# Four tiles at once on eight cores: values and masks in the scores' tiling, four rotating banks, one rotary product, a bias column

## The chip, the cores and the metric

The kernel runs as one program on the 8 cores of one Trainium2 chip. The cores do not talk to each other. The metric is the device time in microseconds of the slowest core. Besides the time of repeated runs there is one profiled execution, read on its slowest core.

## The reference

Four sequences of 512 tokens, 128 channels, go through four residual steps, each ended by a layer norm: a linear recurrence over time, six layers of windowed attention with a feed-forward, a full attention with 16 heads and tanh-clamped scores, and a gated channel mix. The six layers are what the change touches:

```python
def local_attention(q, k, v):                  # windows of 32, each sees itself and the one before
    sim = einsum('bhwie,bhwje->bhwij', bq, bk2) * QK_SCALE
    sim = where(mask, -finfo.max, sim)         # causal band; nothing before the sequence
    attn = softmax(sim, -1)
    return einsum('bhwij,bhwje->bhwie', attn, bv2)

def attn_layer(x, Wqkv, qs, ksc, Wo):
    q, k, v = split(x @ Wqkv, 3)               # 16 heads of 64
    q, k = l2norm(q) * qs, l2norm(k) * ksc
    q = q * cos * scale + rotate_half(q) * sin * scale
    k = k * cos * inv + rotate_half(k) * sin * inv
    return local_attention(q, k, v) @ Wo

def ffn_layer(x, g, bln, W1, b1, W2, b2):
    xn = layernorm(x) * g + bln
    a, gate = split(xn @ W1 + b1, 2)           # 341 each
    return a * gelu(gate) @ W2 + b2

for i in range(6):
    x = attn_layer(shift_tokens(x), ...) + x
    x = ffn_layer(shift_tokens(x), ...) + x
```

All data are fp32.

## The kernel before

Two cores share a sequence: both compute recurrence and six layers for all 512 tokens, and each computes the second attention for its half of the queries. The tokens are cut into 4 tiles of 128, so the six layers are 24 slots (`SLOTS`, slot s is tile s % 4 of layer s // 4). Every engine runs the same loop over `p` (L597, L849, L1195, L1307), here called phases: in phase p slot p is projected, slot p-1 is normalised, turned and scored, slot p-2 gets its softmax and weighed values, and slot p-3 its output projection and feed-forward. The order of the stages within a phase is written out by hand for each engine, and an engine does strictly what stands next. All waits are on semaphores.

A slot's stages: `project` (L317) makes six chunks of 512 columns of q (0, 1), k (2, 3) and v (4, 5), in three single-pass products each. ScalarE squares the q and k chunks (`square_chunk`, L683), VectorE multiplies each by the table twice (`rotate`, L961): the cosine product goes into `qk`, the one with swapped halves into `sine`. It sums the squares (`sum_squares`, L973). GpSimd adds sine to qk (`add_sine`, L1268) and scales by the inverse norms (`scale_heads`, L1272). TensorE turns the chunk (`turn`, L327) and ScalarE copies it out (`keep_turned`). `score` (L334) first lays the mask into both banks of `ps_s` by two products with an identity of 128 rows, then adds the scores: for each of 8 head pairs and 4 windows two products in tiles of 64 rows by 32 columns, one for each head of the pair, into the two banks. VectorE takes the maximum (`tops`) and subtracts it (`subtract_tops`), ScalarE takes exponents, TensorE turns the result (`turn_probs`). `weigh` (L361) multiplies it by values. For that, SyncE copies the values of each window into a block-diagonal buffer `v_block` (`block_values`, L239), so that a product of 128 rows by 32 columns with 128 moving columns makes both heads of a pair at once, in the bank `o`. VectorE divides by the sums (`scale_output`, L1013), once for each group of four pairs. TensorE turns the rows (`turn_output`) and projects (`out_projection`). The feed-forward goes through `center`, `variance`, `gates`, `values_of` and `down`. Because the norm's shift is left out of `f_x`, `bias_products` (L404) makes W1 times the shift at the start of a layer, in six products with one column, and `add_bias` (L1027) adds b1.

Each bank of PSUM is claimed in TensorE's order (`claim`, L283): the next writer of a bank waits until its last reader is done. Projections, turned chunks, turned weights and turned outputs, 14 claims a phase, rotate over the three banks g0, g1, g2. An fp32 product shows as two records in the trace, a transpose and a single-pass product as one.

## Time and profile before

| | |
|---|---|
| three runs | 577.75, 579.02, 579.62 us, median 579.02 |
| the profiled execution | 578.05 us, its span on the slowest core (core 4) 576.3 |
| spans of the cores | 567.8 to 576.3 us |
| busy on that core | TensorE 523.8, ScalarE 427.3, VectorE 427.2, GpSimd 323.1 us |
| largest line groups | GpSimd additions (L1270) 123.2, scaling of heads (L1276) 99.5, table loads of ScalarE 68.0, products L323 69.7, the two rotary products 64.4 and 65.1 us |
| waits of VectorE for the deviation (L1038) | 29.9 us in 24 times |
| waits of GpSimd for the inverse norms (L1276) | 125.0 us |

Times in a timeline are counted from the start of the span. A timeline line gives start, time from the first start to the last end of the merged instructions, engine, line, operation, what is written and read, and the count; in brackets the idle time before it and who ended it. Ends of matrix products are modelled and overlap the next start, so stages are measured from start to start.

### The profile page before, as it was taken

Reading aid. Unit: us, or ns where it says so; the run is one execution under the profiler, and the core shown is the slowest. Engines: PE = TensorE matmul, PEld = TensorE weight load, DVE = VectorE, ACT = ScalarE, POOL = GpSimd, SP = SyncE. Lnnn points to the kernel's source line nnn. Section 1 sums busy time; section 2 is a strip of 40 time slices with the busy share of each in tenths; the row PEclk is TensorE's granted clock in tenths of the full one; section 3 lists DMA queues with packets and bytes.
Section 4 is the critical chain, followed back from the end, with each engine's and each line's share of the span. In section 5 each row is a group of like instructions: output and inputs, shape, how many; then the busy total and the mean of one; then the engine's idle time right before and its main releaser. Section 6 shows DMA issues by size and latency. Waiting matters only on the chain. (4 is left out here: it accounts for less than half of the span.)

```text
span 576.3 us, 18787 instructions; the slowest of 8 cores (567.8 to 576.3 us)
## 1 busy us (share of the span) xinstructions
PE 523.8 (91%) x7356; PEld 399.1 (69%) x7356; DVE 427.2 (74%) x830; ACT 427.3 (74%) x868; POOL 323.1 (56%) x301
## 2 busy tenths in 40 slices
PE   4478999999899999999999999999999988689996
PEld 2256878778787788787788787788887754434444
DVE  3588789988799988899788997889986543213445
ACT  2346788888887888877887878977777687477764
POOL 8377677665766658656677557774552000345520
PEclk9999999999999999999999999999999999869995
DMA  7823223225341252511526214263222000000000
GB/s 167 300 65 76 74 69 128 61 72 139 97 146 43 66 162 75 174 49 42 151 76 176 72 39 128 76 175 75 61 81 61 3 1 1 0 1 1 2 1 9
DMA packets 19958, 46.01 MB, mean 80 GB/s; under 512 B 4256, under 2 KB 5664, under 8 KB 18336
## 3 DMA queue, kind: packets, MB, share of 16 engines
q1 hardware_dynamic: 19872, 44.82, 28.1%
q8 instruction: 60, 0.98, 0.7%
q14 instruction: 26, 0.21, 0.1%
HBM read 20.29 MB, written 0.13 MB: 35 GB/s over the span
## 5 line engine op out<-in xcount | busy, mean ns | idle before, releaser
L1276 POOL TENSOR_TENSOR qk<-qk,rnorm 128x512 f32<-128x512 f32 x96 | 99.5, 1045 | 127.7 <-ACT rnorm L695 125.0
L1270 POOL TENSOR_TENSOR qk<-qk,sine 128x512 f32<-128x512 f32 x96 | 123.2, 1284 | 9.8 <-DVE sine L971 9.8
L967 DVE TENSOR_TENSOR qk<-ps_gg,table 128x512 f32<-128x512 f32 x96 | 64.4, 671 | 14.6 <-ACT square L686 11.8
L323 PE MATMUL ps_gg<-w_split,xs_high 128*128 128x512 f32 x144 | 69.7, 484 | 5.8 <-issue 2.9
L641 ACT ACT_TABLE_LOAD x53 | 68.0, 1283 | 1.7 <-PEq L1398 0.7
L971 DVE TENSOR_TENSOR sine<-ps_gg,table 128x512 f32<-128x512 f32 x96 | 65.1, 678 | 0.0
L976 DVE TENSOR_REDUCE norm<-square 128x8 f32<-128x512 f32 x96 | 63.1, 678 | 0.7
L686 ACT ACTIVATE square<-ps_gg 128x512 f32<-128x512 f32 x96 | 54.9, 588 | 8.5 <-PE ps_gg L325 8.4
L325 PE MATMUL ps_gg<-w_split,xs_low 128*128 128x512 f32 x144 | 58.3, 405 | 0.0
L324 PE MATMUL ps_gg<-w_split,xs_high 128*128 128x512 f32 x144 | 57.9, 402 | 0.0
L331 PE MATMUL ps_gg<-ident,qk 128*128 128x128 f32 x384 | 56.6, 279 | 0.7 <-ACT v L713 0.7
L370 PE MATMUL ps_o<-v_block,pT 128*32 128x128 f32 x1536 | 51.9, 276 | 0.0
L348 PEld LDWEIGHTS ps_s<-kT,qT 64*32 64x32 f32 x3072 | 33.6, 105 | 25.6 <-ACT qT L723 13.7
L1253 POOL TENSOR_TENSOR w_split<-raw,w_split 128x512 fp32r<-128x512 f32 x36 | 45.8, 1283 | 9.2 <-ACT w_split L668 9.2
L370 PEld LDWEIGHTS ps_o<-v_block,pT 128*32 128x32 f32 x1536 | 39.0, 109 | 16.6 <-issue 16.3
L348 PE MATMUL ps_s<-kT,qT 64*32 64x64 f32 x3072 | 41.7, 224 | 8.5 <-ACT qT L723 6.7
L331 PEld LDWEIGHTS ps_gg<-ident,qk 128*128 128x128 f32 x384 | 41.9, 141 | 8.3 <-issue 5.7
L737 ACT ACTIVATE oT<-ps_gg 128x512 f32<-128x512 f32 x48 | 28.5, 597 | 25.3 <-PE ps_gg L378 25.2
L388 PE MATMUL ps_f<-oT,tail 128*128 128x128 f32 x384 | 46.9, 275 | 0.0
L388 PEld LDWEIGHTS ps_f<-oT,tail 128*128 128x128 f32 x384 | 44.9, 192 | 0.1
L1298 POOL TENSOR_SCALAR kT<-kT,gamma 128x257 f32<-128x257 f32 x8 | 9.2, 1155 | 61.1 <-ACT kT L789 61.1
L1123 DVE RECIPROCAL kT<-ps_f 128x257 f32<-128x257 f32 x7 | 12.4, 1768 | 34.4 <-PE ps_f L521 34.4
(192 smaller groups left out, 1164.1 us busy)
## 6 DMA issues: line engine op xcount, KB each, us to landing
v_block<-v SPq DMA_DIRECT2D x144, 128.0 KB, 2.4
raw<-in_wqkv SPq DMA_DIRECT2D x6, 1536.0 KB, 8.4
tail<-in_tail SPq DMA_DIRECT2D x6, 1088.0 KB, 8.3
v_block<-v SPq DMA_DIRECT2D x84, 64.0 KB, 2.0
raw<-in_wqkv SPq DMA_DIRECT2D x3, 512.0 KB, 8.1
qks<-in_qks SPq DMA_DIRECT2D x6, 128.0 KB, 6.2
tail<-in_last SPq DMA_DIRECT2D x1, 704.0 KB, 4.2
rope<-in_rope SPq DMA_DIRECT2D x1, 512.0 KB, 8.6
```

Of the source, the lines that this page charges most:

```text
L323: nc.tensor.matmul(g, xs_high[:, s % 2, :], weights(s, 0)[:, part], start=True, stop=False)
L325: nc.tensor.matmul(g, xs_low[:, s % 2, :], weights(s, 0)[:, part], start=False, stop=True).then_inc(projected[c], 1)
L331: last = nc.tensor.transpose(g[:, k * P:(k + 1) * P], qk[:, s % 2, c, k * P:(k + 1) * P], ident[:, :])
L348: last = nc.tensor.matmul(ps_s[W * w:W * w + W, z * CHUNK + E * pair:z * CHUNK + E * pair + 2 * W], qT[rows, pair, W * w:W * w + W], kT[ro ...
L370: last = nc.tensor.matmul(heads(o[W * w:W * w + W, P * k:P * k + P]), pT[:, 4 * g + k, W * w:W * w + W], values[:, w, 4 * g + k, :, :], st ...
L388: last = nc.tensor.matmul(bank["f0"][:, 0:P], wo[:, pair * C:(pair + 1) * C], oT[:, pair, :], start=(pair == 0), stop=(pair == PAIRS - 1))
L641: nc.scalar.preload_act_table_set(name)
L967: nc.vector.tensor_tensor(heads(qk[:, s % 2, c, :]), heads(bank_of[c]), cos, ALU.mult)
L971: nc.vector.tensor_tensor(sine[:, c, :].rearrange("p (h s f) -> p h s f", s=2, f=E // 2), swapped, sin, ALU.mult).then_inc(rotated[c], 1)
L976: nc.vector.tensor_reduce(norm2[:, s % 2, c, :], heads(square[:, c, :]), AX_X, ALU.add).then_inc(norm2_done[c // 2], 1)
L1270: nc.gpsimd.tensor_tensor(qk[:, s % 2, c, :], qk[:, s % 2, c, :], sine[:, c, :], ALU.add).then_inc(added[c], 1)
L1276: nc.gpsimd.tensor_tensor(part, part, rnorm[:, s % 2, c, :].unsqueeze(2).to_broadcast([P, 8, E]), ALU.mult).then_inc(scaled[c], 1)
```

## The change

It touches only the six layers and what shares their buffers, in these parts:

- `weigh` uses tiles of 64 rows by 32 columns like `score`, one product for each head, pair and window (64 instead of 32 products a slot), and writes both banks of `ps_s`. `v_block` with its zeros becomes `v_window`, with the two heads' values in the two halves of the partitions. `scale_output` is one operation on both banks. The scores of the next slot wait for it.
- The mask is laid by eight products in the same tiles instead of two full ones.
- The bank `o` is free and joins g0, g1 and g2: `PROJECTS`, `TURNS`, `PROBS` and `OUTPUTS` say who takes which.
- `rotate` is one product of 1024 columns, the chunk read twice against cosine and sine, into `products`; `add_sine` adds the cosine half and the sine half read with its halves swapped. `qk` has one buffer instead of two, so `add_sine` waits for the turn of the slot before.
- The norm's shift is a 129th column of `f_x` in a layer's first tile, so that `gates` and `values_of` make W1 times the shift beside their own; `bias_products` is gone, `add_bias` is two steps of two small additions, and the gelu waits for the first.
- All four engines have new orders.

```diff
-bank_of = [bank[n] for n in ("g1", "g0", "g1", "g2", "g2", "g1")]
-turn_bank = [bank[n] for n in ("g0", "g2", "g0", "g1")]
-prob_bank = [bank[n] for n in ("g2", "g0")]
-output_bank = [bank[n] for n in ("g1", "g0")]
+PROJECTS, TURNS = ("g1", "g2", "o", "g2", "o", "g2"), ("g0", "o", "o", "g1")
+PROBS, OUTPUTS = ("g2", "g0"), ("g1", "g0")
+bank_of, turn_bank, prob_bank, output_bank = ([bank[n] for n in uses] for uses in (PROJECTS, TURNS, PROBS, OUTPUTS))
...
         claim("s", S["subtracted"], s + 1)
-        for z in range(2):
-            nc.tensor.matmul(heads(ps_s[:, z * CHUNK:(z + 1) * CHUNK]), ident_bf[:, :], mask[:, (0 if t == 0 else 1):(1 if t == 0 else 2), :].to_broadcast([P, PAIRS, 2 * W]),
-                             start=True, stop=False, skip_group_check=True)
+        for w in range(WINDOWS):
+            k = 0 if t == 0 and w == 0 else 1
+            for z in range(2):
+                rows = slice(E * z, E * z + E)
+                nc.tensor.matmul(heads(ps_s[W * w:W * w + W, z * CHUNK:(z + 1) * CHUNK]), ident_bf[rows, E * z:E * z + W], mask[rows, k:k + 1, :].to_broadcast([E, PAIRS, 2 * W]),
...
-    o = claim("o", o_scaled[g], s + 1)
-    values = v_block[:, s % 2].rearrange("p w (z j e) -> p w j z e", z=2, e=E)
-    for k in range(4):
+        claim("s", S["o_scaled"], s + 1)
+    for pair in range(4 * g, 4 * g + 4):
         for w in range(WINDOWS):
-            last = nc.tensor.matmul(heads(o[W * w:W * w + W, P * k:P * k + P]), pT[:, 4 * g + k, W * w:W * w + W], values[:, w, 4 * g + k, :, :],
-                                    start=True, stop=True, tile_position=(0, W * w), skip_group_check=True)
+            for z in range(2):
+                rows = slice(E * z, E * z + E)
+                last = nc.tensor.matmul(ps_s[W * w:W * w + W, z * CHUNK + E * pair:z * CHUNK + E * pair + E], pT[rows, pair, W * w:W * w + W],
+                                        v_window[rows, s % 2, w, E * pair:E * pair + E],
+                                        start=True, stop=True, tile_position=(E * z, W * w), skip_group_check=True)
...
-def bias_products(s):
-
-    if s % TILES == 0:
-        f, w1 = claim("f0", S["bias_done"], s // TILES + 1), tail_of(s, W1_AT, 6 * P)
-        for j in range(6):
-            last = nc.tensor.matmul(f[:, j:j + 1], w1[:, j * P:(j + 1) * P], layer_col(s, 1), start=True, stop=True, skip_group_check=True)
-        last.then_inc(S["bias_mm"], 1)
...
 def hidden(s, name, lo, read, done):
     pe.wait_ge(S["normed"], s + 1)
+    if s % TILES == 0:
+        pe.wait_ge(S["shift_kept"], s // TILES + 1)
     f, w1 = claim(name, S[read], s + 1), tail_of(s, W1_AT, 6 * P)
+    n = P + 1 if s % TILES == 0 else P
     for j, size in enumerate(HID_CHUNKS):
-        last = nc.tensor.matmul(f[0:size, j * P:(j + 1) * P], w1[:, lo + j * P:lo + j * P + size], f_x[:, :], start=True, stop=True, skip_group_check=True)
+        last = nc.tensor.matmul(f[0:size, j * HCOLS:j * HCOLS + n], w1[:, lo + j * P:lo + j * P + size], f_x[:, 0:n], start=True, stop=True, skip_group_check=True)
     last.then_inc(S[done], 1)

...
+    at(out_projection, p - 3, 0)
     at(out_projection, p - 3, 1)
-    at(turn, p - 1, 2, "g0")
-    at(turn, p - 1, 3, "g1")
+    at(turn, p - 1, 2)
+    at(turn, p - 1, 3)
+    at(turn_probs, p - 2, 0)
     in_last(value_products, p - 6, 1)
-    at(turn_probs, p - 2, 0, "g2")
     at(center, p - 3)
-    at(turn_probs, p - 2, 1, "g0")
-    at(bias_products, p - 3)
-    at(project, p, 2, "g1")
+    in_last(key_products, p - 7, 1)
+    at(turn_probs, p - 2, 1)
+    in_last(key_mean_square, p - 5)
+    at(project, p, 2)
     at(variance, p - 3)
-    in_last(key_mean_square, p - 5)
-    at(project, p, 3, "g2")
-    in_last(key_products, p - 7, 1)
+    at(project, p, 3)
     at(weigh, p - 2, 0)
     in_last(key_products, p - 6, 0)
+    at(weigh, p - 2, 1)
+    at(gates, p - 3)
     in_last(key_mean, p - 4)
-    at(turn, p - 1, 0, "g0")
-    at(gates, p - 3)
+    at(turn, p - 1, 0)
     in_last(key_norms2, p - 7, 1)
+    at(turn, p - 1, 1)
+    at(project, p, 0)
+    at(project, p, 1)
     at(values_of, p - 3)
-    at(project, p, 0, "g1")
     at(score, p - 1, 0)
-    at(turn, p - 1, 1, "g2")
-    at(project, p, 1, "g0")
-    at(weigh, p - 2, 1)
+    in_last(value_products, p - 5, 0)
     at(score, p - 1, 1)
-    in_last(value_products, p - 5, 0)
     in_last(key_variance, p - 4)
-    at(turn_output, p - 2, 0, "g1")
+    at(turn_output, p - 2, 0)
+    at(turn_output, p - 2, 1)
+    at(project, p, 4)
+    at(project, p, 5)
     in_last(key_norms2, p - 6, 0)
-    at(project, p, 4, "g2")
-    at(turn_output, p - 2, 1, "g0")
-    at(project, p, 5, "g1")
     at(down, p - 3)
-    at(out_projection, p - 2, 0)
...
-    after(dve, turned[c], s - 1)
-    cos = table[:, s % 2, 2 * (c // 2):2 * (c // 2) + 1, :].to_broadcast([P, 8, E])
-    nc.vector.tensor_tensor(heads(qk[:, s % 2, c, :]), heads(bank_of[c]), cos, ALU.mult)
-    swapped = bank_of[c].rearrange("p (h s f) -> p h s f", s=2, f=E // 2)[:, :, ::-1, :]
-    sin = table[:, s % 2, 2 * (c // 2) + 1:2 * (c // 2) + 2, :].rearrange("p a (s f) -> p a s f", s=2).to_broadcast([P, 8, 2, E // 2])
     after(dve, added[c], s)
-    nc.vector.tensor_tensor(sine[:, c, :].rearrange("p (h s f) -> p h s f", s=2, f=E // 2), swapped, sin, ALU.mult).then_inc(rotated[c], 1)
+    both = table[:, s % 2, 2 * (c // 2):2 * (c // 2) + 2, :].unsqueeze(2).to_broadcast([P, 2, 8, E])
+    nc.vector.tensor_tensor(products[:, c, :, :].rearrange("p k (h e) -> p k h e", e=E), heads(bank_of[c]).unsqueeze(1).to_broadcast([P, 2, 8, E]), both,
...
-def scale_output(s, g):
-
-    dve.wait_ge(weighed[g], s + 1)
+def scale_output(s):
+
+    dve.wait_ge(weighed[1], s + 1)
     dve.wait_ge(S["rtotal_done"], s + 1)
-    after(dve, o_turned[g], s)
-    nc.vector.tensor_tensor(heads(o_rows[:, g * CHUNK:(g + 1) * CHUNK]), heads(bank["o"]), rtotal[:, s % 2, 8 * g:8 * g + 8].unsqueeze(2).to_broadcast([P, 8, E]),
-                            ALU.mult).then_inc(o_scaled[g], 1)
+    after(dve, o_turned[1], s)
+    dst = o_rows[:, :].rearrange("p (j z e) -> p z j e", z=2, e=E)
+    nc.vector.tensor_tensor(dst, ps_s[:, :].rearrange("p (z j e) -> p z j e", z=2, e=E),
+                            rtotal[:, s % 2, :].rearrange("p (j z) -> p z j", z=2).unsqueeze(3).to_broadcast([P, 2, PAIRS, E]), ALU.mult).then_inc(S["o_scaled"], 1)

 def add_attention(s):
...
-def add_bias(s):
+def add_bias(s, which):

     if s % TILES == 0:
-        dve.wait_ge(S["bias_mm"], s // TILES + 1)
-        at_col = s // TILES * LAYER_COLS + 3
-        nc.vector.tensor_tensor(hidden_bias[:, s // TILES % 2, :], bank["f0"][:, 0:6], cols[:, at_col:at_col + 6], ALU.add).then_inc(S["bias_done"], 1)
+        dve.wait_ge(S[("values_done", "gates_done")[which]], s + 1)
+        at_col, f = s // TILES * LAYER_COLS + 3 + 3 * which, bank[("f1", "f0")[which]]
+        for lo, n, size in ((0, 2, P), (2, 1, HID_CHUNKS[2])):
+            last = nc.vector.tensor_tensor(hidden_bias[0:size, s // TILES % 2, 3 * which + lo:3 * which + lo + n].unsqueeze(2),
+                                           f[0:size, lo * HCOLS:(lo + n) * HCOLS].rearrange("p (j n) -> p j n", n=HCOLS)[:, :, P:P + 1],
+                                           cols[0:size, at_col + lo:at_col + lo + n].unsqueeze(2), ALU.add)
+        last.then_inc(S["bias_done"], 1)
+
+def next_shift(s):
+
+    if s % TILES == 0:
+        after(dve, S["gates_done"], s)
+        after(dve, S["values_done"], s)
+        nc.vector.tensor_copy(f_x[:, P:P + 1], layer_col(s, 1)).then_inc(S["shift_kept"], 1)
...
+    at(subtract_tops, p - 2)
+    in_last(normal_keys, p - 5)
+    at(add_feed_forward, p - 4)
+    at(add_attention, p - 3)
+    at(sum_squares, p - 1, 0)
     in_last(square_normal, p - 5)
-    at(add_feed_forward, p - 4)
+    in_last(keep_keys, p - 7, 0)
+    at(split_x, p)
     at(sum_squares, p - 1, 1)
-    at(sum_squares, p - 1, 0)
-    at(add_attention, p - 3)
-    in_last(keep_keys, p - 7, 0)
+    at(guard_norms, p - 1, 0)
     in_last(key_mix, p - 4)
-    at(split_x, p)
-    at(guard_norms, p - 1, 0)
     at(sum_weights, p - 2)
-    at(add_bias, p - 3)
+    at(next_shift, p - 3)
+    at(invert_totals, p - 2)
     at(scale_centered, p - 3)
     at(rotate, p, 2)
     at(sum_squares, p, 3)
-    at(invert_totals, p - 2)
+    at(add_bias, p - 3, 1)
     at(rotate, p, 3)
     in_last(scale_normal, p - 5)
+    at(scale_output, p - 2)
+    at(sum_squares, p, 2)
     in_last(center_keys, p - 4)
-    at(scale_output, p - 2, 0)
     in_last(square_centered_keys, p - 4)
-    at(sum_squares, p, 2)
+    in_last(keep_keys, p - 7, 1)
+    at(add_bias, p - 3, 0)
     at(guard_norms, p, 1)
+    at(rotate, p, 0)
+    at(rotate, p, 1)
     at(gate_values, p - 3)
-    at(rotate, p, 0)
-    at(scale_output, p - 2, 1)
-    at(rotate, p, 1)
-    in_last(keep_keys, p - 7, 1)
     at(tops, p - 1)
-    in_last(normal_keys, p - 4)
-    at(subtract_tops, p - 1)
...
+
     pool.wait_ge(rotated[c], s + 1)
-    nc.gpsimd.tensor_tensor(qk[:, s % 2, c, :], qk[:, s % 2, c, :], sine[:, c, :], ALU.add).then_inc(added[c], 1)
+    after(pool, turned[c], s)
+    split = lambda ap: ap.rearrange("p (h s f) -> p h s f", s=2, f=E // 2)
+    nc.gpsimd.tensor_tensor(split(qk[:, c, :]), split(products[:, c, 0, :]), split(products[:, c, 1, :])[:, :, ::-1, :], ALU.add).then_inc(added[c], 1)

```

The stages under `in_last` belong to the second attention's keys and run in the last phases only. GpSimd's new order has both additions of q ahead of the weight splits 3 and 1 and of the scalings of q. ScalarE's new order has both `keep_values` of slot p-1 at the start of the phase, `exponents` before `split_x`, and `keep_turned(p-1, 1)` before the table load for the roots.

## Rows read from the trace of the kernel before

**Rows 1.** The page, section 1: busy us, share of the span, instructions.

```profile
PE 523.8 (91%) x7356; PEld 399.1 (69%) x7356; DVE 427.2 (74%) x830; ACT 427.3 (74%) x868; POOL 323.1 (56%) x301
```

**Rows 2.** Timeline of TensorE, one phase and the next one's start.

```profile
325.42 1.95 PE L388 MATMUL ps_f<-oT,tail 128*128 128x128 f32 x16
...
330.91 1.08 PE L370 MATMUL ps_o<-v_block,pT 128*32 128x128 f32 x32
331.92 0.66 PE L331 MATMUL ps_gg<-ident,qk 128*128 128x128 f32 x4
...
334.45 0.61 PE L342 MATMUL ps_s<-mask,ident_bf 128*128 128x512 bf16 x2
334.99 0.86 PE L348 MATMUL ps_s<-kT,qT 64*32 64x64 f32 x64
335.77 0.66 PE L331 MATMUL ps_gg<-ident,qk 128*128 128x128 f32 x4
...
337.06 1.08 PE L370 MATMUL ps_o<-v_block,pT 128*32 128x128 f32 x32
338.20 0.86 PE L348 MATMUL ps_s<-kT,qT 64*32 64x64 f32 x64
...
340.60 0.63 PE L378 MATMUL ps_gg<-ident,o_rows 128*128 128x128 f32 x4 [0.26 <-DVE sine L971]
...
342.43 1.95 PE L388 MATMUL ps_f<-oT,tail 128*128 128x128 f32 x16
...
346.22 1.40 PE L409 MATMUL ps_f<-cols,tail 128*128 128x1 f32 x12
347.48 0.48 PE L323 MATMUL ps_gg<-w_split,xs_high 128*128 128x512 f32 x1
```

**Rows 3.** The same view: variance products of slots 0 and 20.

```profile
67.54 0.38 PE L402 MATMUL ps_f<-cent,mean_w 128*128 128x128 f32 x2
...
418.26 0.38 PE L402 MATMUL ps_f<-cent,mean_w 128*128 128x128 f32 x2
```

**Rows 4.** Timeline of VectorE in the same phase.

```profile
324.61 1.23 DVE L1002 TENSOR_TENSOR probs<-ps_s,top 128x1024 f32<-128x1024 f32 x1
325.75 0.71 DVE L1055 SCALAR_TENSOR_TENSOR xa<-ps_f,cols,xf 64x128 f32<-64x128 f32 x2
326.49 1.28 DVE L976 TENSOR_REDUCE norm<-square 128x8 f32<-128x512 f32 x2
327.80 0.59 DVE L1024 TENSOR_TENSOR xf<-ps_f,xa 64x128 f32<-64x128 f32 x2
...
328.63 0.17 DVE L981 TENSOR_SCALAR norm<-norm 128x16 f32<-128x16 f32 x1
...
331.07 0.35 DVE L1038 SCALAR_TENSOR_TENSOR f_x<-ps_f,cols,rstd 128x128 f32<-128x128 f32 x1 [1.14 <-ACT rstd L654]
331.55 0.69 DVE L967 TENSOR_TENSOR qk<-ps_gg,table 128x512 f32<-128x512 f32 x1
...
332.75 0.68 DVE L976 TENSOR_REDUCE norm<-square 128x8 f32<-128x512 f32 x1
...
335.95 0.74 DVE L981 TENSOR_SCALAR norm<-norm 128x16 f32<-128x16 f32 x1
```

**Rows 5.** Timeline of GpSimd beside the two guards.

```profile
330.01 1.05 POOL L1276 TENSOR_TENSOR qk<-qk,rnorm 128x512 f32<-128x512 f32 x1 [6.01 <-ACT rnorm L695]
...
335.39 1.27 POOL L1270 TENSOR_TENSOR qk<-qk,sine 128x512 f32<-128x512 f32 x1
```

**Rows 6.** The page, section 5: GpSimd's additions.

```profile
L1270 POOL TENSOR_TENSOR qk<-qk,sine 128x512 f32<-128x512 f32 x96 | 123.2, 1284 | 9.8 <-DVE sine L971 9.8
```

**Rows 7.** Waits of TensorE: in total, times, longest us.

```profile
PE ps_s L348 <- issue: 1.2, 2, 1.0
```

134 lines of the change are left out of this document (64 added, 70 removed).

## The prediction

> **What bounds the kernel now.** I read the page's busy shares first: TensorE is busy for 91% of the span, VectorE for 74%, GpSimd for 56% [rows 1]. A mean over the whole span hides the stages, so the next view was TensorE in order of time over one phase of the six-layer loop. A phase is one turn of the hand-written order, in which four tiles are in work at different stages. It begins with the output projection at 325.42 us and the next begins at 342.43, so a phase takes 17.01 us; the only wait with a releaser in it is 0.26 us, before the second turn of the output [rows 2]. TensorE is all but full. A phase in which a layer starts has the six bias products besides, 1.26 us (346.22 to 347.48) [rows 2]. Slots 0 and 20 have their variance product at 67.54 and 418.26 us [rows 3]: 20 full phases take 350.7 us, 17.5 each. This is 61% of the span and all that the change can move much.
>
> VectorE was read over the same phase. It works without a pause except for 1.14 us, in which it waits for the standard deviation of the feed-forward norm [rows 4]. So 17.01 - 1.14 = 15.87 us are its own work, little less than TensorE's. Both must get shorter for the phase to get shorter, and the new order of each must not make the other wait. The critical chain at the end of the span (the second attention and the last norms, some 85 us) is hardly touched.
>
> **The change part by part.**
>
> *Weighed values in the scores' tiling.* Now a slot's two groups are 32 records each (16 products of 128 rows by 32 columns, two passes each). From their first start to the next stage's are 1.01 us (330.91 to 331.92) and 1.14 us (337.06 to 338.20), so 2.15 us a slot [rows 2]. After, each group has 64 records of 64 by 32 with 64 moving columns, which is word for word the form of a score group. The row for that is 334.99 to 335.77, 0.78 us [rows 2]. The second group follows the first in the same form, so it needs no change of tiling before it; I take 1.5 us for both (1.4 to 1.6): -0.65 us a phase. The weight loads and products double in number, as they are now for the scores, and the score row already holds that price.
> Here a rule speaks against the change. The Trainium skill, "TensorEngine Tiling (Array Packing)", section "Instruction Overhead", gives each matmul some 60 cycles and says: "Don't take tiling factor from a dimension that's already small"; the change takes its factor from a moving dimension cut from 128 to 64. Were the 64 records paid one after another at that price, a group would take an estimated 1.6 us instead of 1.0 and the kernel would lose. The score row at 0.78 us for 64 records says that in this tiling they overlap, so the sum goes by the row.
>
> *Masks.* Two products of 128x128 with 512 columns take 0.54 us (334.45 to 334.99) [rows 2]. After, eight of 64x32 with 512 columns. If all eight tiles run side by side, as the score row suggests, 512 columns pass once instead of twice: 0.27 us. If the two row halves don't overlap it is 0.54, and if none does, eight times half of 0.54, 2.16 us. I take 0.27, because the row with the same tiles and the same two banks is the score row: -0.27 us.
>
> *Tiling changes.* Now the tiling changes around each weighed group, the masks and each score group; after, the weighed groups stand together and masks and scores too. The second weighed group costs 0.13 us more than the first, and what differs is that another tiling follows it (1.14 against 1.01) [rows 2]. I take one such 0.1 us for what is saved beyond the rows above; bounds 0 and 0.3.
>
> *Banks.* With weighed values in the scores' two banks, the bank o joins the other three and 14 claims a phase rotate over four banks instead of three. That is what the 0.26 us wait for a rotation was for (a bank not yet read by VectorE) [rows 2]: it goes. TensorE's phase becomes 17.01 - 0.65 - 0.27 - 0.1 - 0.26 = **15.7 us**.
>
> *Rotary product.* Two products of 128x512 out of PSUM take 1.20 us (331.55 to 332.75). One of 128x1024 out of PSUM is shown by the subtraction of the tops, 1.14 us start to start (324.61 to 325.75) [rows 4]. That saves 0.06 x 4. The output is scaled in one such operation instead of two: another 0.06. Together -0.3 us: VectorE's own work becomes 15.6 us. This is why "half as many instructions" brings so little: these run at one element a cycle and their fixed part is mostly overlapped.
>
> *VectorE's wait.* From the start of the addition of the attention (327.80) to the scaling of the centred tile (331.07) pass 3.27 us, of which 1.14 idle: 2.13 us of work. The new order puts the two sums of squares (326.49 to 327.80, 1.31 us) after that addition instead of before it: 3.44 us of work cover the 3.27 us chain through TensorE and ScalarE. The wait shrinks from 1.14 to 0 (if the addition waits for TensorE anyhow) up to 0.4 us. The latter applies when the chain hangs on the exponents: ScalarE's new order runs them ahead of the split of x, right behind the subtraction, which now opens the phase.
> *A lock.* The guard of the norms takes 0.17 us once and 0.74 us the next time [rows 4]. At the short one GpSimd is idle, at the long one it is in an addition that ends at 336.66, and the guard ends at 336.69 [rows 5]. If it falls into a gap of GpSimd, VectorE's work is another 0.6 us shorter, 15.0 us. By my layout it does: the rotated sums of chunk 3 end some 0.3 us before it. The Trainium skill, "SBUF — State Buffer", section "Who interferes with whom", says that an fp32 tensor_scalar in a two-port mode and a GpSimd instruction lock each other out for a whole instruction. The trace agrees with its 0.17 and 0.74 us. By that rule the guard's place in the order is worth about half a microsecond a phase, either way.
>
> *Laid out by hand* from these rows, with TensorE at 15.7 us: the masks come 10.7 us after the phase begins, and the scaled output that frees their banks is done at 10.2. The second query projection comes at 9.2, its bank is free at 9.0; the first turned output at 12.5, its bank is free at 12.2. Each margin is 0.2 to 0.5 us. So TensorE stays the bound, but nothing is left to spare.
>
> *GpSimd.* Its additions (96 of 1.28 us) [rows 6] now read two tensors, one with its halves reversed, and write a third. Both forms read two full tensors, so I take the same time (bounds: 1.28 and half more, 1.9). It is busy for 56% [rows 1]. The two additions moved ahead of the weight splits end before the query norms arrive, so they delay nothing. At 1.9 us each the phases with weight splits would be late by some 2 us a layer. The cleared buffer (two memsets to one small one) lies under transfers at the start: 0.
>
> *Bias.* The six products go (1.26 us of TensorE), for a 129th column in six products. Instead VectorE has five small operations, about 0.8 us, and the gelu of that tile waits for one of them. Queued behind the first addition on VectorE is the second rotation, and TensorE waits for that bank. Net -0.9 us in each of six phases (-1.3 to 0).
>
> *Transfers and v.* Both halves of v are now kept at the start of the next phase. Their windows are wanted a phase later, and the block copies have the same sizes, so 0. The single qk buffer makes GpSimd wait for the turn of the slot before, which TensorE did a phase earlier: 0.
>
> **Sum.** 20 phases x (17.01 - 15.7 = 1.3) = 26; six layer starts x 0.9 = 5.4; the partial phases at both ends about 1: -32 us. The profiled execution took 578.05 us (span 576.3), the median of the runs is 579.02. That gives 546 against the profiled one and **547 us** against the median.
>
> **Rivals.**
> 1. VectorE becomes the bound: guard locked out and 0.4 us of the wait left, 15.6 + 0.4 = 16.0 to 16.2 us a phase. For it: its own work is 15.6 us. Against: the guard's new place. Price 0.4 x 20 = 8 us: 555 (551 to 560).
> 2. Hand-offs miss: TensorE waits for VectorE's scaled output, then VectorE for the scores, about 16.5 us a phase: 564 (560 to 570). For it: margins of 0.2 us; slower GpSimd additions lead here too.
> 3. The change doesn't do what it says: the masks' tiles run one by one, 2.16 us instead of 0.27, +1.9 us in each of 24 slots, +45: 592. If only the two row halves overlap, four passes or 1.1 us, it is 566. Against: the score row.
> 4. Slower: TensorE runs out of instructions. The change adds two groups of 64 pairs side by side. Before a score group the trace has two waits on nothing but issue, the longest 1.0 us [rows 7]. If each of the 48 new groups met such a 1.0 us, +48: 595. It decides from 32 / 48 = 0.67 us a group. Against: only two in 48 groups show it now.
> 5. Better: all waits gone and the tiling changes worth 0.3 us, 15.4 us a phase: 539.
>
> **Chances.** Forecast (541 to 551) 0.46; rival 1 0.27; rival 2 0.12; rival 3 in full 0.03; rival 4 0.05; rival 5 0.05; the whole gain given back by waits, 0.02. The range 540 to 566 takes in the forecast, rival 1 and most of rival 2, some 0.83. A measurement of this kernel tells 0.3% from no change. Faster: 0.46 + 0.27 + 0.12 + 0.05 = 0.90; same 0.02; slower 0.03 + 0.05 = 0.08.
>
> **What would show it.** Weighed groups of 64 records in 0.7 to 0.8 us; masks done in about 0.3 us; no wait for a rotation before a turned output; the fused product near 1.2 us; no or little wait before the centred tile's scaling; phases of 15.7 us. Phases of 16 us with TensorE waiting on VectorE would say rival 1; waits before the masks for the scaled output, rival 2; idle TensorE on issue in tiled groups, rival 4. The forecast is wrong if a margin of 0.2 us in my layout is negative on the chip, because each is paid every phase.

## The result, and the profile after

| | before | after |
|---|---|---|
| median us | 578.4 | 592.2 |
| profiled execution, span | 578.05, 576.3 | 592.73, 590.9 |
| TensorE records | 7356 | 8964 |

The changed kernel is slower: ratio 1.022, 95% interval 1.019 to 1.025, so clear of no change, but not of 2%. The forecast was 547 us, in a range of 540 to 566.

The page of after, section 1, answers to [rows 1]; below it the span and the mean granted clock of four of its cores:

```profile
PE 512.0 (87%) x8964; PEld 414.4 (70%) x8964; DVE 424.1 (72%) x734; ACT 426.4 (72%) x868; POOL 316.1 (53%) x300
...
core 0: 590.9 us, clock 0.924
core 1: 579.5 us, clock 0.928
core 2: 579.9 us, clock 0.964
core 3: 561.7 us, clock 0.985
```

Before, all eight cores ended within 567.8 to 576.3 us at clocks of 0.978 to 0.985; now they range from 561.7 to 590.9. Core 3 is the one to read first, because its clock is that of before (0.985, as core 3 had there). One phase of it, in the timeline of TensorE (start, us, records; [idle before]), answers to [rows 2]:

```profile
109.62 1.95 PE L395 MATMUL ps_f<-oT,tail 128*128 128x128 f32 x16
...
115.09 1.49 PE L376 MATMUL ps_s<-v_window,pT 64*32 64x64 f32 x128
116.51 0.93 PE L418 MATMUL ps_f<-f_x,tail 128*128 128x128 f32 x6
...
120.36 0.41 PE L347 MATMUL ps_s<-mask,ident_bf 64*32 64x512 bf16 x8
120.58 1.49 PE L353 MATMUL ps_s<-kT,qT 64*32 64x64 f32 x128
122.01 1.09 PE L385 MATMUL ps_gg<-ident,o_rows 128*128 128x128 f32 x8
...
124.99 1.95 PE L395 MATMUL ps_f<-oT,tail 128*128 128x128 f32 x16
```

This phase takes 15.37 us (109.62 to 124.99), less than the 15.7 forecast, without a wait. But only 4 of core 3's first 20 phases are this short (15.4 to 15.5 us); the mean of the 20 is 17.1, where it was 17.5. What is new stands in the others. The same view of core 0, only the rows of the scores, and then the waits of TensorE on core 3 (in total, times, longest us), which answer to [rows 7]:

```profile
75.78 0.80 PE L353 MATMUL ps_s<-kT,qT 64*32 64x64 f32 x53
78.12 0.42 PE L353 MATMUL ps_s<-kT,qT 64*32 64x64 f32 x23 [1.55 <-issue]
...
93.39 1.47 PE L353 MATMUL ps_s<-kT,qT 64*32 64x64 f32 x126
96.65 0.30 PE L353 MATMUL ps_s<-kT,qT 64*32 64x64 f32 x2 [1.79 <-issue]
```

```profile
PE ps_s L353 <- issue: 16.8, 12, 2.8
PE ps_s L376 <- issue: 10.7, 8, 1.6
```

In the middle of a run of small products TensorE stands still, mostly for 1 to 3 us, with nothing that the profile shows it to wait for; the views call this "issue". Behind some of the long stops the granted clock is low. Core 2 in stretches of 2 us (us of the stretch, TensorE's busy us and records, clock, share of DMA, GB/s):

```profile
92.00:94.00 2.00, 0.65 (x63) 1.00 0.03 8
94.00:96.00 2.00, 0.00 (x0) 0.71 0.82 221
96.00:98.00 2.00, 1.76 (x9) 0.50 1.02 430
98.00:100.00 2.00, 2.00 (x7) 0.50 0.35 143
100.00:102.00 2.00, 2.00 (x10) 0.58 0.13 33
102.00:104.00 2.00, 2.00 (x20) 1.00 0.64 167
```

Here the engine did nothing for about 3.6 us, and from within that time on it got 0.50, the level of 1.2 GHz, for about 7 us. Some 5.5 us of them were work, which costs nearly as much again as the stop. So the balance has three terms. Core 3, at the same clock before and after, shows two of them. TensorE's busy time in the whole span was 519.4 us there and is 488.8: -30.6. Its idle time grew from 54.5 (573.9 - 519.4) to 72.9 (561.7 - 488.8): +18.4. This core gained 12.2 us. The third term is the clock. On core 0 the busy time is 512.0, 23 us more than on core 3 for the same records, and the idle time 78.9. Against the slowest core before (523.8 busy, 52.5 idle) that is -11.8 + 26.4 = +14.6, the loss: the kernel is as late as its latest core. Cores 0 and 1 had 0.81 from about 102 to 261 us; two or four cores sometimes show that with the kernel before too, its cause stays open, and the ratios leave out the executions in which it slowed a die most (one of after's four, 620.0 us). Without these two cores the slowest would be core 6 with 583.8 us, still 7.5 later than before; core 6 has stops of 40.2 us in 21 in the two kinds of run, and its low clock is in stretches at 0.50.

### The profile page after: what moved, and what is told of

Same layout as the page of the kernel before. It is cut to its first block, busy times and chain, and to the rows that moved or that the text cites. A ratio compares the mean times of both kernels' runs of the same rounds, so it can differ in the third digit from the quotient of the medians.

```text
span 590.9 us, 21945 instructions; the slowest of 8 cores (561.7 to 590.9 us)
## 1 busy us (share of the span) xinstructions
PE 512.0 (87%) x8964; PEld 414.4 (70%) x8964; DVE 424.1 (72%) x734; ACT 426.4 (72%) x868; POOL 316.1 (53%) x300
## 3 DMA queue, kind: packets, MB, share of 16 engines
q8 instruction: 72, 1.18, 0.9%
## 4 chain that ended last, share of the span: by engine, by line
PE 78%; issue 8%; DVE 6%; ACT 4%; DMA 2%; SPq 1%; POOL 0%; DVEq 0%; ACTq 0%
PE ps_f L395 8%; PE ps_f L418 7%; PE ps_s L376 6%; PE ps_s L353 6%; PE ps_gg L385 5%; PE ps_gg L325 4%; PE ps_gg L327 4%; PE ps_gg L326 4%; PE ps_gg L333 3%; PE ps_gg L363 3%; PE ps_o L333 3%; PE ps_f L431 3%; DMA raw<-in_wqkv 2%; PE ps_o L325 2%; PE ps_o L327 2%
## 5 line engine op out<-in xcount | busy, mean ns | idle before, releaser
L1272 POOL TENSOR_TENSOR qk<-products 128x512 f32<-128x512 f32 x96 | 121.9, 1281 | 12.0 <-DVE products L967 12.0
L967 DVE TENSOR_TENSOR products<-ps_gg,table 128x1024 f32<-128x1024 f32 x72 | 85.9, 1216 | 3.9 <-ACT square L687 3.9
L1252 POOL TENSOR_TENSOR w_split<-raw,w_split 128x512 fp32r<-128x512 f32 x36 | 45.8, 1284 | 23.4 <-ACT w_split L669 23.4
L353 PE MATMUL ps_s<-kT,qT 64*32 64x64 f32 x3072 | 40.2, 231 | 18.6 <-issue 18.6
L687 ACT ACTIVATE square<-ps_gg 128x512 f32<-128x512 f32 x72 | 43.0, 597 | 10.6 <-PE ps_gg L327 10.6
L376 PE MATMUL ps_s<-v_window,pT 64*32 64x64 f32 x3072 | 39.7, 231 | 11.8 <-issue 11.6
L376 PEld LDWEIGHTS ps_s<-v_window,pT 64*32 64x32 f32 x3072 | 34.0, 107 | 22.2 <-issue 21.3
L325 PE MATMUL ps_gg<-w_split,xs_high 128*128 128x512 f32 x96 | 44.8, 466 | 4.2 <-DVE products L967 4.1
L418 PE MATMUL ps_f<-f_x,tail 128*128 128x128 f32 (+3 forms) x288 | 44.8, 295 | 1.4 <-DVE a_cent L1071 1.0
L418 PEld LDWEIGHTS ps_f<-f_x,tail 128*128 128x128 f32 (+1 forms) x288 | 37.8, 188 | 6.1 <-issue 1.3
L327 PE MATMUL ps_gg<-w_split,xs_low 128*128 128x512 f32 x96 | 39.8, 415 | 0.0
L326 PE MATMUL ps_gg<-w_split,xs_high 128*128 128x512 f32 x96 | 39.8, 414 | 0.0
L1291 POOL TENSOR_TENSOR v_window<-v_window 128x514 f32<-128x514 f32 x21 | 24.3, 1157 | 17.7 <-ACT v_window L812 16.7
## 6 DMA issues: line engine op xcount, KB each, us to landing
raw<-in_wqkv SPq DMA_DIRECT2D x3, 512.0 KB, 8.7
rope<-in_rope SPq DMA_DIRECT2D x1, 512.0 KB, 9.9
```

Of the source, the lines that this page charges most:

```text
L325: nc.tensor.matmul(g, xs_high[:, s % 2, :], weights(s, 0)[:, part], start=True, stop=False)
L326: nc.tensor.matmul(g, xs_high[:, s % 2, :], weights(s, 1)[:, part], start=False, stop=False)
L327: nc.tensor.matmul(g, xs_low[:, s % 2, :], weights(s, 0)[:, part], start=False, stop=True).then_inc(projected[c], 1)
L353: last = nc.tensor.matmul(ps_s[W * w:W * w + W, z * CHUNK + E * pair:z * CHUNK + E * pair + 2 * W], qT[rows, pair, W * w:W * w + W], kT[ro ...
L376: last = nc.tensor.matmul(ps_s[W * w:W * w + W, z * CHUNK + E * pair:z * CHUNK + E * pair + E], pT[rows, pair, W * w:W * w + W], v_window[ ...
L418: last = nc.tensor.matmul(f[0:size, j * HCOLS:j * HCOLS + n], w1[:, lo + j * P:lo + j * P + size], f_x[:, 0:n], start=True, stop=True, ski ...
```

## The experiments

Each is a kernel of its own, compared with the kernel before on the same chip; an interval in brackets is the 95% interval of the ratio. "Records" are TensorE's; one record of a product is two instructions, its weight load and itself. A run of 64 records is a group, the change puts two together.

**The groups apart, all or only the weighed ones.** e1 makes both changes of order below to the changed kernel, e2 only the first, so that its scores stay together:

```diff
-                    at(project, p, 3)
                     at(weigh, p - 2, 0)
-                    at(weigh, p - 2, 1)
+                    at(project, p, 3)
                     at(gates, p - 3)
                     at(turn, p - 1, 0)
+                    at(weigh, p - 2, 1)
...
-                    at(score, p - 1, 1)
                     at(turn_output, p - 2, 0)
                     at(turn_output, p - 2, 1)
                     at(project, p, 4)
+                    at(score, p - 1, 1)
                     at(project, p, 5)
```

> The changed kernel with only TensorE's order altered: other work (the third k projection, gates, a turn) stands between the two weighed groups, and the turned outputs and a v projection stand between the two score groups, so no more than 64 pairs of small records follow each other (72 with the masks). Theory A (instruction supply: a run of 128 pairs, 256 instructions in 1.4 us, is used up faster than the next instructions arrive; the idle then also lets the clock fall to half): waits on issue of TensorE fall from 28 to 30 us to under 8 us, granted clocks of the cores come back to 0.97 to 0.985, phases are 15.7 to 16.0 us (four more changes of tiling at 0.1 us), time 540 to 555 us. Theory B (the waits on issue come from the greater number of instructions or from transfers that fill the queues, wherever the groups stand): waits on issue stay at 20 us or more, time 580 to 595. Theory C (eight tiles at once draw a lower clock by themselves): waits go, but long stretches at a granted clock of 0.81 stay on some cores, time 565 to 590.

> The changed kernel with only the two weighed groups set apart on TensorE; masks and both score groups stay together (136 pairs). Theory A: the waits on issue before weighed groups (10.7 to 11.6 us in 8 times) vanish, those within the score groups (17 to 19 us in 11 or 12 times) stay, time about 575 to 585. Theory B: both stay as they are.

e1: ratio 0.989 (0.986 to 0.992), slowest core of the profile 567.7 us, clocks 0.978 to 0.987 on all. Waits of TensorE in e1, then in e2:

```profile
PE ps_gg L385 <- DVE products L967: 8.0, 17, 1.3
...
PE ps_s L376 <- issue: 4.5, 6, 1.0
PE ps_s L353 <- issue: 4.2, 3, 1.9
```

```profile
PE ps_s L353 <- issue: 25.5, 13, 4.7
...
PE ps_s L376 <- issue: 3.7, 7, 1.0
```

With groups of 64 most of the stops go (8.7 us in 9 are left) and the clock stays; where only the weighed ones are apart, theirs shrink to 3.7 us and those of the scores stay (ratio 1.010, 1.007 to 1.012). So it is the length of a run that counts. e1 missed its expected 540 to 555 us (569.5 in the profiled execution): its new order makes TensorE wait 8.0 us for the rotary products, and VectorE 26.5 us for the scores.

**The weighed values wide, as before.** e3: products of 128 rows by 32 with 128 columns, into the scores' banks; all else as changed.

```diff
-                        for w in range(WINDOWS):
-                            for z in range(2):
-                                ... matmul(ps_s[32 rows, 64 columns], pT[rows, pair, W * w:W * w + W], v_window[rows, ...], tile_position=(E * z, W * w))
+                        for w in range(WINDOWS):
+                            ... matmul(ps_s[32 rows, 128 columns], pT[:, pair, W * w:W * w + W], v_block[:, ...], tile_position=(0, W * w))
```

> The changed kernel with the weighed values in the old form: 128 rows by 32 columns, 128 moving columns, block-diagonal values, 32 records a group instead of 64, now into the scores' two banks, group by group. Masks, scores, banks, orders and the rotary product as in the change. Theory A: the two weighed groups are 128 instructions together and cost about 2.1 us instead of 1.42; their waits on issue vanish, those of the score groups stay; phases 16.1 us, time 575 to 590. Theory C (tiles of 64 rows in weighing lower the clock): the granted clock of the cores comes back to 0.98.

561.0 us, ratio 0.971 (0.967 to 0.975): the best kernel of this study, faster than before and than the change, and 14 us below its expected range, because the stops in the scores shrank too. Timeline, and waits:

```profile
95.89 1.95 PE L392 MATMUL ps_f<-oT,tail 128*128 128x128 f32 x16
...
101.36 1.96 PE L374 MATMUL ps_s<-v_block,pT 128*32 128x128 f32 x64
103.24 0.93 PE L415 MATMUL ps_f<-f_x,tail 128*128 128x128 f32 x6
...
111.77 1.39 PE L392 MATMUL ps_f<-oT,tail 128*128 128x128 f32 x11
```

```profile
PE ps_s L352 <- issue: 10.1, 6, 4.0
```

The phase is 15.88 us, half a microsecond longer than the narrow one (both groups 1.88 us instead of 1.42), but the run of weighed values has half the instructions and never stops. The six stops left in tiled work are in the scores.

**Is it the transfers?** e4: the changed kernel with only the first 64 columns of the later layers' weights loaded (so it computes with wrong weights).

> The changed kernel with nearly all loads of weights for later layers left out: the qkv weights of layers 1 to 5 and the tails of layers 2 to 5 load only 64 columns, so these layers compute with the weights of the first ones, and the output is not the reference's. Instructions and orders are the same. If the waits on issue come from transfers in the way (theory B), TensorE's waits on issue fall from 28 us to under 8 us. By theory A they stay within a third, since most of them stand where the transfer engines are idle: 20 to 28 us, and the time is 565 to 592.

```profile
PE ps_s L376 <- issue: 13.1, 8, 2.1
PE ps_s L353 <- issue: 12.2, 9, 2.0
```

The stops stay, 25.3 us of them, so the transfers don't cause them. They lengthen some: the longest of a core in the loop is 2.0 to 2.4 us without the weights and 2.5 to 4.3 with them (one of e3's took 4.0 us, from 277 us on, with DMA at 0.92 in the 2 us before it). One time was taken, 573.8 us against the 592.2 of the change; how much of that is shorter stops and how much is clock was not separated.

**Fixed places?** e6: ten transposes, 20 instructions, once ahead of the loop.

> The changed kernel with ten transposes of the identity (20 instructions) ahead of the six layers and nothing else. If TensorE stops at fixed places of its instruction stream, every 256 instructions, each stop moves ten pairs toward the front of its group: the first two, with 23 and 2 records left in the score group, now have 33 and 12 left (one more or less for a wait of its own). If the stops come from the moment (transfers, a semaphore late), the counts left don't shift by ten. Time as the changed kernel's, 580 to 595.

```profile
76.60 0.51 PE L353 MATMUL ps_s<-kT,qT 64*32 64x64 f32 x34 [2.20 <-issue]
94.42 0.34 PE L353 MATMUL ps_s<-kT,qT 64*32 64x64 f32 x13 [1.78 <-issue]
```

The stops with 23 and 2 records left now have 34 and 13 left. The 20 instructions and a wait put ahead push the scores back by that much, and the stops stay where they were in the count of the whole stream. The places belong to the instruction stream.

A trace holds every instruction of TensorE (products, weight loads, waits), so they can be counted through. Over the 20 kernels of this study and their 8 cores TensorE stood still on issue for more than 0.15 us 2068 times, apart from a stop of 2.9 us near the start of most cores' traces. 2067 of these stops stand where the count, divided by 256, leaves 187, 188 or 189. The traces also hold the packets of the instruction queue, each of 16384 bytes. Core 0 of the changed kernel has 18574 instructions of TensorE (72.6 times 256) and 72 packets, core 4 of the kernel before 15383 (60.1 times 256) and 60. The pages, section 3, before and after (packets, MB, share):

```profile
q8 instruction: 60, 0.98, 0.7%
q8 instruction: 72, 1.18, 0.9%
```

And in 2067 of the 2068 stops TensorE goes on 0.9 to 1.7 us after the end of the last such packet that had begun, mostly 1.4. On core 3 of the changed kernel, for one, a packet lasts from 71.45 to 72.36 us and the stop in the scores ends at 73.84. So a stop is a wait for the next 256 instructions. What decides when a packet is asked for was not followed.

**The place pinned.** From phase to phase the place moved by 21 records. e13 puts 42 instructions more into every phase, e14, e15 and e17 add to that 11, 48 and 38 small products once ahead of the loop, so that the work of a phase is the same in all four.

```diff
+                def small(n, matrix):
+                    for k in range(n):
+                        w = k % WINDOWS
+                        nc.tensor.matmul(bank["f0"][W * w:W * w + W, 0:E], matrix[0:E, 0:W], matrix[0:E, 0:E], start=True, stop=True, tile_position=(0, W * w))
...
                         claim("f0", S["attended"], s + 1)
+                        small(10, ident)
+                        small(1, ident_bf)
```

> The changed kernel with 11 small products of the 64x32 tiling (42 instructions of TensorE, some 0.25 us) ahead of the output projection in every phase; their result is overwritten. A phase of the changed kernel takes 42 instructions less than 3 times 256: the place at which TensorE runs out moved by 21 records from phase to phase (23 records left in the scores, then 2). With 42 more it should stay where it is. Theory (fixed steps of 256 instructions in the stream): every full phase stops once, with some 23 records of the scores left, 1.5 to 2 us each, 30 to 40 us over some 20 phases, and 585 to 605 us. Rival (stops come when something else is late): stops scattered over the runs as in the changed kernel, some 30 us, the time that of the changed kernel and 6 us, 590 to 600. The places decide between them, not the time.

> The same with 11 more small products once, ahead of the loop, which moves the fixed place by 23 records. Theory: every full phase has two stops, with some 46 records left in the scores and some 8 in the weighed values, 1.3 and 1.5 us: 50 to 65 us of waits on issue, 600 to 630 us. Rival: no difference from the kernel without them.

> The same with 48 small products once ahead of the loop, which puts the fixed place at the start of the scores (some 120 records left) and early in the weighed values (some 82 left). In the changed kernel no stop was seen with more than 71 records left, but for one on one core, so a step that falls there costs nothing. Theory: waits on issue in the runs of small products under 10 us, clock above 0.975 on every core, phases of 15.4 + 0.25 us, and 550 to 568 us, although the kernel does more work than the changed one. Rival: some 30 us of waits on issue and 590 to 600 us.

> As e13 to e15 (the same work in every phase), with 38 small products once ahead of the loop. In those three every stop of a run stood at one place: 44 and 6 records left (e13), 66 and 29 (e14), 13 (e15, where the other step has some 102 left and shows no stop); the places differ by the records put ahead, 23 and 97, less 128. So here they are 121 left in the scores and 83 in the weighed values. Theory: hardly a stop there, waits on issue under 8 us, and since the 21 records of filling cost some 0.55 us a phase (225.81 to 226.29 us and the change of tiling in e14), 550 to 568 us. Rival (the stops grow elsewhere): over 20 us of waits and 580 or more.

One row of each repeated pattern (e13 twice, e14, e15, e17):

```profile
98.83 0.69 PE L359 MATMUL ps_s<-kT,qT 64*32 64x64 f32 x44 [1.74 <-issue]
111.78 0.31 PE L382 MATMUL ps_s<-v_window,pT 64*32 64x64 f32 x6 [1.77 <-issue]
```

```profile
143.38 0.45 PE L382 MATMUL ps_s<-v_window,pT 64*32 64x64 f32 x29 [1.86 <-issue]
```

```profile
114.84 0.34 PE L359 MATMUL ps_s<-kT,qT 64*32 64x64 f32 x13 [1.78 <-issue]
```

```profile
146.99 0.38 PE L391 MATMUL ps_gg<-ident,o_rows 128*128 128x128 f32 x2 [0.61 <-issue]
```

| | left in scores / weighed | waits on issue us | us | ratio |
|---|---|---|---|---|
| e13 | 44 / 6 | 52.6 in 38 | 612.5 | 1.062 |
| e15 | 13 / (102, none) | 41.6 in 27 | 603.8 | 1.046 |
| e17 | behind them / (83, none) | 29.3 in 25 | 586.6 | 1.017 |
| e14 | 66 (2 times) / 29 | 23.7 in 17 | 586.9 | 1.016 |

This bears the mechanism out. The same places stop in most phases, and they move by just the records put ahead: 44 + 97 - 128 = 13, 44 + 23 = 67 where 66 is seen. The 128 is the step, 256 instructions, within a run that has no waits in it. The same work takes 587 or 612 us by its place alone. The places themselves were missed: one phase had been counted wrongly, so the first three were 21 records from those aimed at. e13 came out above its expected 585 to 605, e14 below its 600 to 630 and with 23.7 us of waits instead of 50 to 65, and what was to cost nothing (e15, 550 to 568) had one stop of mostly 1.5 to 1.8 us a phase. e17 then was where I wanted it, and missed too: with 121 left in the scores there is hardly a stop at the step itself (3 of them, 5.3 us), but the next step is 128 records on, 7 records behind the run, and there it stops 21 times, 23.6 us. A run of 256 instructions meets one step at its start and one at its end, and the second comes before the next packet is there. Over all cores of the nine kernels with the small weighed products and runs of 128 scores, a step with under 40 records of the scores left stopped in 448 of 464 cases, one with 64 to 87 left in 63 of 304, and one with 88 to 103 left in none of 112; in the weighed values none of 916 with 56 or more left stopped.

**A cheaper filling.** e18: the 42 instructions in the scores' tiling ahead of the masks.

> The same filling of 42 instructions a phase, but ahead of the masks, in the tiling of the scores and spread over both row halves (some 0.24 us instead of 0.55), with 18 small products ahead of the loop. The places are then some 122 records left in the scores and 64 in the weighed values. At 66 left e14 had 0.2 to 0.5 us in two phases of 16. Theory: waits on issue under 12 us, 544 to 562 us, the first kernel of the changed form that beats both the kernel before and the wide form (561). Rival: at 64 left each phase stops for about 1 us, 20 us of waits and 570 to 585.

28.8 us of waits on issue in 25, of them 21 behind the scores, as in e17; ratio 1.034 (1.027 to 1.042), far from the expected 544 to 562 us. In the profile cores 2 and 3 had a clock of 0.93 and ended at 591.4 and 584.4 us, for a reason not found, so its time tells nothing of the filling. The other six, at 0.973 to 0.979, ended at 564.8 to 575.0, where all eight of e17 ended at 575.6 to 585.4: there the cheaper filling is worth some 10 us. Places that spare both runs (some 100 left in the scores, 62 in the weighed values) were not tried.

**The wide form, improved?** All start from e3. e5 puts the two score groups apart, e9 puts one of them between the turned outputs; e16 has e13's filling, with which two phases are five steps.

> The kernel with the old wide form of the weighed products (E3) and, besides, the two score groups set apart by the two turned outputs and one v projection. No run of small records is longer than 72 pairs. Theory A: the waits on issue inside score groups (10 us in 6 times in E3) fall under 3 us, half-speed stretches inside the layers vanish, phase 16.0 to 16.2 us (15.88 in E3, two more changes of tiling), time 545 to 556. If the waits came from the number of instructions as such, they stay near 10 us and the time is 561 or more.

> The wide form of the weighed products (E3) with TensorE's order: query projections, masks and first score group, values, first turned output, second score group, second turned output, v projections. In E5 the second score group ended some 2 us later than in E3 and VectorE waited 23 us in all for it before the tops; here it ends about 0.9 us later than in E3 and 1.2 us of other work stand between the groups. If the price of E5 was that hand-off: VectorE's waits before the tops fall from 23 to under 8 us, the waits on issue stay under 6 us (10 in E3), time 550 to 560. If the tilings or the order cost by themselves: 563 or more.

> The kernel with the wide weighed values (128 fewer instructions a phase), with the same 42 instructions a phase, so that two phases are 5 times 256, and 19 small products ahead of the loop: the places in the scores are then some 62 and some 126 records before their end in turn. Theory: the six stops of the wide kernel (10.1 us, with some 25 records left, two of them long beside the transfers of a layer's weights) go or shrink to 3 us, the 42 instructions cost 0.25 us in each of 21 phases (5 us), and the time is 552 to 561. Rival (the long stops are the transfers' doing, wherever the place is): 561 to 568.

```profile
DVE top L979 <- PE ps_s L352: 23.3, 23, 2.8
```

```profile
PE ps_gg L382 <- DVE products L964: 11.9, 7, 2.3
```

e5 (565.0 us, 0.978, 0.976 to 0.980) has 1.7 us of stops in the scores instead of 10.1, but VectorE now waits for the late scores in every phase (first row, e5), and gives all back; it was expected at 545 to 556. e9 (573.5, 0.992) moved the waits: its phases in which a layer starts take 18.4 to 20.0 us, with TensorE waiting for the rotary products before the turned outputs (second row, e9), and it misses its expected range by 13 us. e16 (578.4, 1.003) still had 9.9 us of stops in 9 (19 left, one of them 3.0 us) because of the same 21 records, and its filling takes 0.6 us a phase; it was expected at 552 to 561. e3's order is the best found.

The same order on the changed kernel, e10:

> The changed kernel's small weighed products with the same order of scores as E9 and, between the two weighed groups, the third k projection and the gates. Theory: phases near 15.8 us, waits on issue 5 to 12 us, time 552 to 567, so within 1% of E9 although TensorE has 0.5 us a phase less to do. If small weighed products pay once they stand apart, it is faster than E9; if the instruction supply still takes what they save, it is not.

591.2 us, ratio 1.021 (1.019 to 1.024), a miss by 24 us. A stop at a step met a layer's weights behind a group of scores:

```profile
358.39 1.63 PE L418 MATMUL ps_f<-f_x,tail 128*128 128x129 f32 x6 [5.05 <-issue]
361.63 1.09 PE L385 MATMUL ps_gg<-ident,o_rows 128*128 128x128 f32 x4 [1.61 <-DVE products L967]
```

The clock was 0.50 for the next 9 us. Its undisturbed phases are as long as e9's (16.20 us); where all of the 18 us between the two lie was not followed.

**The parts of the change by themselves.** In e5: e7 has the old masks, e8 two rotary products. In the kernel before: e11 has the tiled masks only, e12 the single rotary product.

> E5 with the masks laid by two full products of 128x128 as before the change, in place of eight in tiles. The masks cost 0.54 us instead of 0.22, so +0.32 us in each of 24 slots where TensorE is the bound: +5 to +8 us against E5. If VectorE or a hand-off is the bound there, less than 3 us.

> E5 with the rotary product in two operations of 128x512 each into the same buffer, as before the change, in place of one of 128x1024. VectorE's work grows by about 0.06 us for each of 4 chunks, 0.24 us a phase: +0 to +5 us against E5, by how often TensorE waits for a rotation.

> The kernel before with one part of the change: the masks in eight tiles instead of two full products. The masks cost 0.22 us instead of 0.54, and TensorE is nearly full there: -0.3 us in 20 phases, -4 to -8 us against before. If VectorE (15.9 us of 17.0 with its wait) sets the phase: less than 2 us.

> The kernel before with one part of the change: one rotary product of 1024 columns and the single qk buffer, the addition on GpSimd reading both halves. VectorE saves 0.06 us for each of 4 chunks a phase, and the 0.26 us wait for a rotation may shrink: 0 to -6 us against before. If the longer operation frees a bank later for TensorE than the two short ones did, +0 to +3 us.

e7 567.5 and e8 567.9 us against e5's 565.0: each part is worth some 2.5 us there. e12: 0.997 (0.994 to 0.999). e11: 1.000 (0.998 to 1.002), though the masks took what was forecast:

```profile
321.24 0.41 PE L345 MATMUL ps_s<-mask,ident_bf 64*32 64x512 bf16 x8
321.47 0.85 PE L351 MATMUL ps_s<-kT,qT 64*32 64x64 f32 x64
```

```profile
PE ps_s L351 <- ACT qT L726: 12.6, 23, 0.9
```

The 0.23 us instead of 0.54 turned into a wait of the scores for ScalarE's copy of the queries, 12.6 us where it was 6.7. In the kernel before, a shorter TensorE part alone bought nothing.

## Why the prediction was wrong

*Weighed values in the scores' tiling.* 1.42 us for both groups, 1.5 forecast. The duration was right and the step failed all the same, in its last sentence: the scores' row does not hold the price of twice as many instructions. It is the row of a group of 64 that stands alone, and the change makes runs of 128 of both. The forecast put nothing for that; it cost 27.5 us of stops on core 3 and 30.2 on core 0, and the low clock behind them. By the rule of the Trainium skill, "TensorEngine Tiling (Array Packing)", section "Instruction Overhead", a group would have taken an estimated 1.6 us. The trace has 0.71 (half of 1.42), so its price per matmul does not hold for these tiles; its advice, not to take tiling from a dimension that is already small, held through the instruction count: e3, which follows it, is 5% faster than the change (561.0 against 592.2).

*Masks.* 0.22 us (120.36 to 120.58), forecast 0.27. Right. *Tiling changes, banks.* The phase of 15.37 us against 15.7 says that these were, if anything, too low; the wait for a rotation is gone from it. *Bias.* The one phase of core 3 in which a layer starts and nothing stops takes 15.86 us, 0.5 more than the others, where it was 18.9 and 1.9 more: -1.4, just beyond the forecast's -1.3 to 0.

*Rotary product.* 1216 ns, as assumed. *A lock.* In this phase the two guards take 0.17 and 0.18 us instead of 0.17 and 0.74 [rows 4], and the scaling of the centred tile, which waited 1.14 us there, doesn't wait: rival 1 didn't come. Timeline of VectorE, core 3:

```profile
113.75 0.17 DVE L978 TENSOR_SCALAR norm<-norm 128x16 f32<-128x16 f32 x1
...
115.36 0.35 DVE L1041 SCALAR_TENSOR_TENSOR f_x<-ps_f,cols,rstd 128x128 f32<-128x128 f32 x1
...
120.44 0.18 DVE L978 TENSOR_SCALAR norm<-norm 128x16 f32<-128x16 f32 x1
```

The Trainium skill, "SBUF — State Buffer", section "Who interferes with whom", has such a guard and a GpSimd instruction lock each other out; by that rule the guard found a gap of GpSimd here, as laid out, and the trace agrees with these two numbers. It did not find one everywhere: over the whole of core 3, 12 of 48 guards take 0.5 to 1.3 us, 16.1 us for all 48, where core 4 before had 13 of 0.4 to 0.8 and 15.2 us. So the half microsecond a phase was not gained; that the stops move the two engines against each other is likely, but not shown.

*Laid out by hand.* The margins held: the view of TensorE's phase has no wait for the scaled output. *GpSimd.* 1281 ns for the addition that reads its halves reversed, against 1284 [rows 6]; the taken end was right.

*Sum.* -30.6 us of TensorE's busy time at the same clock (core 3), against -32 for the whole. What the sum lacked were some 30 us of stops and, on the slowest core, some 20 us of clock, part of which stays unexplained.

*Rival 4* named the mechanism and nearly the time: 595 at 1.0 us a group, deciding from 0.67. Core 0 has 30.2 us in 19 stops in the two kinds of run, 0.63 us for each of 48 groups, just under the deciding value; the rest of the loss is the clock, which the rival did not have, so that its time is near by luck in part. I gave it 0.05, on the ground that only two of 48 groups showed it. That was the wrong reading of [rows 7]: those are groups of 128 instructions set between wide work, and the change doubles the run. Two stops of up to 1.0 us in work so short, with no other cause in the trace, said that the supply was at its edge. The forecast used the edge row as if it were a rate.

## What to carry to other kernels

Count instructions, not only microseconds: TensorE's supply came in steps of 256 instructions here, and a run of 256 that lasts 1.4 us is ahead of it for most places of the step, while runs of 128 between wide work seldom are. A single wait on "issue" inside a group of small products is a warning before their number is doubled. Where one long run of tiny products can be had as half as many wider ones, 0.5 us more of work a phase bought some 30 us here (561.0 against 592.2).

## What the runs showed of the hardware that I had not expected

- The instruction packets grew from 60 (0.98 MB) to 72 (1.18 MB), 16384 bytes each, one for every 256 instructions of TensorE, weight loads and waits counted. 2067 of 2068 stops stood at a packet's edge, and two places kept their position through the whole loop, with 17 stops each (e13).
- A stop is mostly 1 to 2 us and at most 2.4 without transfers of weights (e4), up to 5.05 us beside them (e10).
- Behind idle times of 3.6 and 5.05 us the granted clock was 0.50 for the next 5.5 and 9 us of work (core 2 of after, above; e10).
- Tiled products of 64 columns pass at 11 ns a record (1.42 us for 128).
- Eight masks of 512 columns took 0.22 us side by side.
- Moving one and the same phase of work by 23 records in the instruction stream changed the time by 4.2% (612.5 to 586.9, e13 to e14).
